# A three-part decoder layer on one core: two kinds of bfloat16 transposes by DMA, and work dealt out anew between the engines

## The edit

- The 16 transposes of x1_b and the xq transposes of batches 0 to 9 are issued by SyncE as DMA transposes from SBUF to SBUF. TensorE's part, the PSUM tiles and the copies out of them go; xq of batches 10 to 15 is transposed as before.
- The first normalisation (x1) of 12 batches goes from VectorE to ScalarE, which wants a shift (minus mean times root) that VectorE multiplies out. More results go to ScalarE in the same way.
- Seven late residual sums (IN_PSUM) are written back to the PSUM bank that they come from.
- The output of the cross attention lies in its bank in the order of the heads, so that it reads as the other tiles do.
- The order of all instructions and the PSUM tables are new; matmuls that use a part of the array's rows or columns stand closer together.

Calls of each step by engine:

| step | before | after |
|---|---|---|
| x1_b transpose | TensorE 16 (64 instructions) | DMA 16 |
| copy of x1T_b | ScalarE 15, VectorE 1 | none |
| xq transpose | TensorE 16 (32 instructions) | DMA 10, TensorE 6 |
| copy of xqT_s | ScalarE 14, VectorE 2 | ScalarE 6 |
| rounding of x1 to x1_b | ScalarE 12, VectorE 4 | ScalarE 16 |
| normalise_x1 | VectorE 16 | ScalarE 12, VectorE 4 |
| result | VectorE 12, ScalarE 4 | VectorE 6, ScalarE 10 |
| shift_of | VectorE 4 | VectorE 22 |
| ternary_above | VectorE 11, GpSimd 5 | VectorE 9, GpSimd 7 |
| copy_outT | ScalarE 16 | ScalarE 15, VectorE 1 |

```diff
+IN_PSUM = ((0, 0, 0, 0, 0, 0, 0, 0, 0, 0, 0, 0, 0, 0, 0, 0),
+           (0, 0, 0, 0, 0, 0, 0, 0, 0, 0, 0, 0, 0, 1, 1, 1),
+           (0, 0, 0, 0, 0, 0, 0, 0, 0, 0, 1, 0, 1, 0, 1, 1))
...
         def pv(n):
-            return p_out(n).rearrange("p s (g w) -> p s g w", g=GROUPS)
+            return p[OUT[n]][:].rearrange("p (h w) -> p h w", h=HEADS)
+
+        def residual(n, i):
+            if IN_PSUM[i][n]:
+                return pv(n)[:, :, 0:HD] if i == 1 else heads(p[(ATT, None, FFN)[i][n]][:, 0:DIM])
+            return heads((r1, r2, r3)[i][n % 2][:])
+
+        def attention(n):
+            return pv(n)[:, :, 0:HD] if IN_PSUM[1][n] else heads(att[n % 2][:])
...
+            def transpose_x1_b(n):
+                sp.dma_start_transpose(x1T_b[n % 2][:], x1_b[n % 2][:].rearrange("p h s -> p (h s)")).then_inc(x1T_b_in[n % 2], 16)
+
+            def transpose_xq(n):
+                sp.dma_start_transpose(xqT_s[n % 2][:], xq[n % 2][:]).then_inc(xqT_in[n % 2], 16)
...
+            sp.wait_ge(x1_b_done, 9)
+            transpose_x1_b(8)
+            sp.wait_ge(xq_done, 5)
+            transpose_xq(4)
+            sp.wait_ge(x1_b_done, 10)
+            transpose_x1_b(9)
+            load_vals(7)
...
-            def transpose_x1_b(n):
-
-                for g in range(GROUPS):
-                    last = nc.tensor.transpose(tile16(X1BT[n], GROUPS, TOK)[:, g, :],
-                                               x1_b[n % 2][:, GH * g:GH * (g + 1), :].rearrange("p h s -> p (h s)"),
-                                               ident_b[:])
-                last.then_inc(x1T_b_done, 1)
...
-                    last = nc.tensor.transpose(p_out(n)[:, g, :], outT_s[n % 2][:, g, :], ident_s[:])
+                    last = nc.tensor.transpose(pv(n)[:, g::GH, :], outT_s[n % 2][:, g, :], ident_s[:])
...
+            def normalise_x1(n):
+
+                nc.scalar.activation(x1[n % X1R][:, :, 0:HD], residual(n, 0), ACT.Identity,
+                                     bias=shift[0][n % 2][:], scale=rstd[0][n % 2][:]).then_inc(x1_done_act, 1)
...
-                nc.vector.scalar_tensor_tensor(out=r3[n % 2][:], in0=x2[n % 2][:], scalar=1.0,
-                                               in1=p[FFN[n]][:, 0:DIM], op0=ALU.mult, op1=ALU.add,
+                nc.vector.scalar_tensor_tensor(out=residual(n, 2), in0=heads(x2[n % 2][:]), scalar=1.0,
+                                               in1=heads(p[FFN[n]][:, 0:DIM]), op0=ALU.mult, op1=ALU.add,
                                                accum_out=total[2][n % 2][:]).then_inc(added[2], 1)
```

More of the change, by code:

```diff
@@ L208, in _ @@
+            load_xT(7)
+            sp.wait_ge(proj, 3)
+            load_xT(8)
+            load_vals(0)
+            load_vals(1)
             load_x(2)
             load_x(3)
[L210 to L217, removed]
+            load_keys(1)
@@ L218, in _ @@
+            load_vals(2)
+            load_keys(2)
+            load_vals(3)
+            load_keys(3)
+            sp.wait_ge(x1_b_done, 1)
+            transpose_x1_b(0)
             load_xT(9)
+            load_keys(4)
+            sp.wait_ge(x1_b_done, 2)
+            transpose_x1_b(1)
             load_x(4)
-            load_keys(0)
-            sp.wait_ge(proj, 5)
             load_xT(10)
             load_x(5)
-            sp.wait_ge(added[0], 1)
+            sp.wait_ge(x1_b_done, 3)
+            transpose_x1_b(2)
@@ L238, in _ @@
+            sp.wait_ge(x1_b_done, 4)
+            transpose_x1_b(3)
+            load_keys(6)
+            load_xT(15)
+            sp.wait_ge(x1_b_done, 5)
+            sp.wait_ge(approx, 3)
+            transpose_x1_b(4)
+            sp.wait_ge(xq_done, 1)
+            transpose_xq(0)
+            load_vals(5)
             load_x(8)
[L239 to L242, removed]
+            sp.wait_ge(x1_b_done, 6)
+            transpose_x1_b(5)
@@ new lines, in _ @@
+            sp.wait_ge(x1_b_done, 7)
+            transpose_x1_b(6)
+            load_x(14)
+            sp.wait_ge(xq_done, 3)
+            transpose_xq(2)
+            load_keys(8)
+            sp.wait_ge(out_ready, 1)
+            store(0)
+            sp.wait_ge(out_ready, 2)
+            store(1)
+            transpose_x1_b(7)
+            load_keys(9)
+            load_x(15)
+            load_vals(6)
+            sp.wait_ge(xq_done, 4)
+            transpose_xq(3)
+            sp.wait_ge(x1_b_done, 9)
@@ new lines, in _ @@
+            store(4)
+            sp.wait_ge(xq_done, 9)
+            transpose_xq(8)
+            load_vals(15)
+            store(5)
+            sp.wait_ge(x1_b_done, 16)
+            transpose_x1_b(15)
+            sp.wait_ge(xq_done, 10)
+            transpose_xq(9)
+            store(6)
+            sp.wait_ge(out_ready, 7)
+            store(7)
+            sp.wait_ge(out_ready_dve, 2)
+            store(8)
+            sp.wait_ge(out_ready, 8)
+            store(9)
+            sp.wait_ge(out_ready, 9)
@@ L421, in _ @@
             root(4, 0)
[L422 to L428, removed]
+            pool.wait_ge(straight, 8)
+            y_real(7)
+            pool.wait_ge(y_cos, 8)
+            y_imaginary(7)
+            pool.wait_ge(exps[3], 2)
+            mask(1, 3)
+            pool.wait_ge(exps[2], 2)
+            mask(1, 2)
             pool.wait_ge(var[0], 6)
@@ L482, in _ @@
             root(1, 1)
-            mask(4, 2)
-            mask(4, 3)
-            pool.wait_ge(exps[2], 6)
-            mask(5, 2)
+            mask(2, 2)
+            pool.wait_ge(x2_done, 2)
+            ternary_above(1)
+            pool.wait_ge(exps[0], 4)
+            mask(3, 0)
+            pool.wait_ge(exps[3], 4)
+            mask(3, 3)
+            pool.wait_ge(exps[2], 4)
+            mask(3, 2)
+            pool.wait_ge(exps[1], 4)
+            mask(3, 1)
+            y_real(9)
+            pool.wait_ge(var[0], 8)
+            variance(7, 0)
+            pool.wait_ge(straight, 11)
+            y_real(10)
+            pool.wait_ge(ve_done[0], 8)
+            root(7, 0)
+            y_imaginary(9)
+            pool.wait_ge(var[2], 1)
+            variance(0, 2)
+            pool.wait_ge(ve_done[2], 1)
+            root(0, 2)
+            pool.wait_ge(var[1], 3)
             variance(2, 1)
@@ L548, in _ @@
+            mask(7, 0)
+            mask(7, 1)
+            pool.wait_ge(x2_done, 6)
+            ternary_above(5)
+            pool.wait_ge(exps[2], 9)
+            mask(8, 2)
+            variance(4, 2)
+            pool.wait_ge(ve_done[2], 5)
+            root(4, 2)
+            pool.wait_ge(exps[1], 9)
+            mask(8, 1)
             pool.wait_ge(straight, 15)
             y_real(14)
-            pool.wait_ge(ve_done[2], 4)
-            root(3, 2)
-            mask(7, 2)
-            mask(7, 3)
@@ L554, in _ @@
-            root(5, 1)
+            pool.wait_ge(var[0], 13)
+            variance(12, 0)
+            pool.wait_ge(y_cos, 15)
+            y_imaginary(14)
+            pool.wait_ge(ve_done[0], 13)
+            root(12, 0)
+            mask(8, 3)
+            pool.wait_ge(var[1], 7)
+            variance(6, 1)
+            pool.wait_ge(ve_done[1], 7)
+            root(6, 1)
+            mask(8, 0)
+            pool.wait_ge(exps[0], 10)
+            mask(9, 0)
+            pool.wait_ge(exps[1], 10)
@@ L587, in _ @@
-            root(13, 0)
-            mask(9, 1)
+            mask(9, 3)
+            pool.wait_ge(var[1], 8)
+            variance(7, 1)
+            pool.wait_ge(ve_done[1], 8)
+            root(7, 1)
+            root(13, 0)
+            pool.wait_ge(var[2], 6)
+            variance(5, 2)
+            pool.wait_ge(exps[2], 11)
+            mask(10, 2)
+            y_imaginary(15)
+            pool.wait_ge(ve_done[2], 6)
+            root(5, 2)
+            pool.wait_ge(exps[1], 11)
+            mask(10, 1)
@@ L683, in _ @@
             root(10, 2)
+            pool.wait_ge(var[2], 12)
+            variance(11, 2)
+            pool.wait_ge(ve_done[2], 12)
+            root(11, 2)
             pool.wait_ge(var[1], 15)
@@ L742, in project @@
             def project(n):
-                for g in range(2):
+                for g in HALVES:
                     if n == 0:
@@ new lines, in _ @@
+            pe.wait_ge(xT_in[1], 48)
+            project(13)
+            pe.wait_ge(exps[0], 5)
+            attend(9)
+            pe.wait_ge(att_done, 4)
+            transpose_x1(5)
+            pe.wait_ge(added[0], 10)
+            pe.wait_ge(x1T_b_in[0], 64)
+            pe.wait_ge(exps[1], 5)
+            pe.wait_ge(keys_in[0], 32)
+            approximate(6)
+            pe.wait_ge(xT_in[2], 48)
+            project(14)
+            pe.wait_ge(maxed[3], 7)
+            pe.wait_ge(x1T_copied, 6)
@@ L1151, in _ @@
-            pe.wait_ge(maxed[3], 9)
-            cumulate(14)
-            weigh(6, 2)
+            pe.wait_ge(maxed[3], 9)
+            pe.wait_ge(xqT_in[0], 48)
+            feed_forward(4)
+            pe.wait_ge(masked[3], 7)
+            weigh(6, 3)
```

(332 more changed lines are left out.)

2423 lines of the change are left out of this document (1016 added, 1407 removed).

## What the kernel has to compute

```python
# 1: circular convolution attention, per head, by FFT
q, kv = x @ W_q.T, x @ W_kv.T                     # (B, S, H, hd)
qf, kvf = unit(fft(q)), unit(fft(kv))             # unit: divided by the norm over the head
x = layernorm(x + ifft(qf * cumsum(kvf, axis=1)).real @ W_o.T)
# 2: causal cross attention, q = x, k = v = ctx, softmax over keys, scale 1/4
x = layernorm(x + mha(x, ctx, ctx))
# 3: ternary feed-forward
x_q = where(x > 0.33, 0.5, where(x < -0.33, -0.5, 0))
w_q = where(w > 0.2, 0.6, where(w < -0.2, -0.6, 0))
x = layernorm(x + x_q @ (w_q + rram_variation).T)
```

## Where the time went without the edit

| | before |
|---|---|
| profiled execution | 160.63 us |
| its span, first to last instruction | 158.9 us |
| TensorE matmul busy | 142.3 us (90%) |
| VectorE busy | 140.4 us (88%) |
| ScalarE busy | 117.5 us (74%) |
| GpSimd busy | 99.2 us (62%) |
| DMA, 13,624 packets, 16.58 MB | mean 104 GB/s |
| chain that ended last | VectorE 42%, TensorE 30%, GpSimd 12%, ScalarE 8%, issue 5% |

### Its profile

One profiled execution on the slowest core, in us unless ns is written; L12 is line 12 of the kernel. 1 busy time (PEld: TensorE's weight loads), 2 busy tenths in 40 slices (PEclk: granted clock), 3 DMA queues, 4 the chain that ended last, 5 costly groups with the idle time before them and its releaser, 6 DMA issues.

```text
span 158.9 us, 4915 instructions
## 1 busy us (share of the span) xinstructions
PE 142.3 (90%) x1821; PEld 96.2 (61%) x1821; DVE 140.4 (88%) x428; ACT 117.5 (74%) x320; POOL 99.2 (62%) x210
## 2 busy tenths in 40 slices
PE   6999999999999999899999999987979899978450
PEld 2844566645777766468655767755747667865230
DVE  0148999999999998999989999999999899999872
ACT  3116566567996899956897898897968988988761
POOL 4000256141489178957777971999766998998742
PEclk9999999999999999999999999999999999999985
DMA  4968702398330123503058232032106011020222
GB/s 105 286 197 238 257 8 66 103 294 304 99 103 2 41 95 103 194 8 127 11 182 270 80 101 67 4 102 77 65 0 199 5 37 37 0 70 0 86 78 71
DMA packets 13624, 16.58 MB, mean 104 GB/s; under 512 B 1568, under 2 KB 9504, under 8 KB 13600
## 3 DMA queue, kind: packets, MB, share of 16 engines
q1 hardware_dynamic: 13600, 16.27, 32.5%
HBM read 14.16 MB, written 2.10 MB: 102 GB/s over the span
## 4 chain that ended last, share of the span: by engine, by line
DVE 42%; PE 30%; POOL 12%; ACT 8%; issue 5%; POOLq 0%; DVEq 0%
DVE x L2067 15%; PE p L747 13%; POOL rstd L349 5%; POOL probs L355 4%; PE p L767 3%; PE p L753 3%; DVE x L2048 3%; POOL ve L344 3%; ACT dev L1449 2%; ACT probs L1431 2%; DVE x L2053 2%; PE p L802 2%; PE p L718 2%; DVE xq L2062 2%; DVE r L2028 2%
## 5 line engine op out<-in xcount | busy, mean ns | idle before, releaser
L355 POOL TENSOR_SCALAR_AFFINE_SELECT probs<-probs 128x512 f32<-128x512 f32 x64 | 41.0, 659 | 4.9 <-ACT probs L1431 4.0
L2067 DVE TENSOR_REDUCE x<-p 128x4 f32<-128x512 f32 x64 | 41.2, 681 | 0.0
L1431 ACT ACTIVATE probs<-p 128x512 f32<-128x512 f32 x64 | 34.9, 603 | 4.8 <-PE p L802 4.8
L747 PE MATMUL p<-w_in,xT_s 128*128 128x512 f32 x64 | 30.2, 602 | 0.3 <-ACT w_in L1391 0.3
L349 POOL TENSOR_TENSOR rstd<-ve,power 128x1 f32<-128x1 f32 x48 | 28.2, 588 | 2.3
L1449 ACT ACTIVATE dev<-r,neg 128x256 f32<-128x256 f32 x48 | 24.3, 510 | 3.8 <-DVE neg L2040 3.2
L344 POOL TENSOR_SCALAR ve<-spread 128x1 f32<-128x1 f32 x48 | 11.1, 231 | 22.2 <-ACT dev L1449 19.4
L334 POOL TENSOR_TENSOR y<-y 128x112 f32<-128x112 f32 x16 | 6.8, 425 | 23.0 <-DVE y L2012 22.9
L802 PE MATMUL p<-x1T,keys 32*128 32x128 f32 x512 | 18.8, 283 | 2.4 <-DVE x L2067 1.7
L802 PEld LDWEIGHTS p<-x1T,keys 32*128 32x128 f32 x512 | 15.8, 186 | 7.4 <-issue 2.7
L809 PE MATMUL p<-probs,vals 128*32 128x128 f32 x512 | 19.8, 278 | 0.5 <-POOL probs L355 0.2
(11 more groups left out here) (75 smaller groups left out, 268.7 us busy)
## 6 DMA issues: line engine op xcount, KB each, us to landing
vals<-ctxV SPq DMA_DIRECT2D x16, 256.0 KB, 3.6
keys<-ctxK SPq DMA_DIRECT2D x16, 256.0 KB, 2.9
xT_s<-xT SPq DMA_DIRECT2D x16, 128.0 KB, 3.1
x_s<-x SPq DMA_DIRECT2D x16, 128.0 KB, 2.7
out<-res SPq DMA_DIRECT2D x16, 128.0 KB, 1.7
wq_s<-w_q SPq DMA_DIRECT2D x1, 256.0 KB, 2.7
wkv_s<-w_kv SPq DMA_DIRECT2D x1, 256.0 KB, 4.0
fw_s<-ffn_wT SPq DMA_DIRECT2D x1, 256.0 KB, 3.9
```

What stands on the lines that cost most here:

```text
L355: nc.gpsimd.affine_select(out=part, in_=part, compare_op=ALU.is_ge, fill=0.0, base=0, pattern=[[0, GH], [1, TOK]], channel_multiplier=-1). ...
L747: last = nc.tensor.matmul(p[PROJ[n]][:], xT_s[n % XR][:, g, :], w_in[:, g, :], start=(g == 0), stop=(g == 1))
L1431: nc.scalar.activation(probs[n % 2][:, c, :, :].rearrange("p g q -> p (g q)"), p[SCORES[n][c]][:], ACT.Exp, scale=HD ** -0.5).then_inc(exp ...
L2067: nc.vector.tensor_reduce(x1[n % X1R][:, c::GH, HD], p[APPROX[n][c]][:].rearrange("p (h k) -> p h k", h=GH), AX.X, ALU.max, negate=True).t ...
```

## On the chip

The kernel now needs 4.1% less time.

The kernel after the change takes 154.05 us (median of 4 runs, 153.54 to 155.0), the kernel before 160.71 us in the same session (4 runs, 160.65 to 160.84). The ratio is 0.9591, 95% interval 0.9567 to 0.9615: 6.7 us faster, and 0.15 us from the forecast 154.2. Medians here are over all runs of a kernel; ratios and intervals leave out a slow run, one more than 1.5% above the fastest of its kernel.

The account below looks back on a forecast made before the run. VectorE was taken to bound the kernel, TensorE close behind; both fall by 7 to 8 us, nearly all on the path, less about 1 us of transfer waits: 160.67 - 6.5 is about 154.2 us, between 150.5 and 161.0.

Parts of the forecast that it names:

- VectorE bounds the kernel, TensorE close behind: Kernel before: VectorE works 19.93 of 20 us from 100 to 120 us; busy 140.43 us, TensorE 142.33, span 158.9.
- the fall of both, 7 to 8 us, as nearly all on the path: Busy times of VectorE and TensorE: both fall by 7 to 8 us, and nearly all of it shortens the kernel.
- The sum of what leaves VectorE, less what comes: VectorE: normalisations, results and roundings leave, 18 shift products come, 6.4 us net; small copies and comparisons add about 1 us.
- For TensorE, scaled from 64 transposes to 84: TensorE: 64 bfloat16 transposes held it 6.2 us, so the 84 it loses hold about 8.1 us.
- The largest single term: VectorE: 12 of 16 normalisations of the first residual leave it, at 513 ns each, 6.2 us.
- what leaves VectorE is gained wherever it goes: Middle of the kernel: work leaving VectorE shortens it, as far as nothing else holds it up; ScalarE stays well under.
- About 1 us of waits on the new transfers: DMA transposes: about 1 us of the gain is taken off for waiting on them.
- The strongest way to the other side: SyncE's queue: 26 transposes in order, two buffers each; ten batches losing 1.2 us give about 165 us; slower overall 0.19.
- The forecast's reason against it: Between rounding and first use: some 20 VectorE instructions stand there, so a slow transpose could pass unseen.
- several times: DMA transpose: it could take several times a plain 128 KB load's 2.7 us to land and still pass unseen.
- the term for VectorE: VectorE: net relief of 6.4 us, plus about 1 us from small copies and comparisons.
- the one for TensorE: TensorE: relief of about 8.1 us from losing 84 bfloat16 transposes.

## Afterwards

### Why the prediction was right

The cause of the 6.7 us is work taken off TensorE and VectorE, both of which count, and not the new order as such. In the changed kernel, repeated matmuls that gave TensorE 5.0 of the 6.6 us back brought the time from 154.05 to 157.6 us; comparisons that nothing reads, which gave VectorE 5.6 of its 8.5 us back, brought it to 156.88 us; work of this kind on both, with the first normalisations back on VectorE and ScalarE's old load, brought it to 160.4 us, which is the 160.7 us of the kernel before within the interval (ratio 0.9929 to 1.0009). In that last run the transposing transfers stayed in, so what the order may gain and the transfers cost could still cancel there; no run parts the two.

What the order does for certain is hide the transfers. The transposes by DMA alone, put into the old order of the instructions, made the kernel 15.5 us slower, 176.17 us, with TensorE standing 14.7 us before operands that were still under way, in one wait of 4.9 us mostly because a transpose stood behind another in SyncE's queue; with transposes and transfers both left out, the same old order took 159.23 us. The new order leaves at least 4.1 us between a rounding and its use, the old one as little as 1.5 us, and a transposing transfer takes 3.0 us from issue to landing. The new order with the old work gains nothing measurable, and the lighter work in the old order was run for the transposes alone; what VectorE's relief would bring in the old order was not run. The order also has a part in TensorE's relief: without the same 84 transposes TensorE's busy time fell by 3.0 us in the old order and by 6.6 us in the whole change.

Point by point:

- "VectorE bounds the kernel, TensorE close behind": true of the kernel before, but too strong for what the change is worth. In the changed kernel each counts: 5.6 us of VectorE's busy time were worth 2.8 us and 5.0 us of TensorE's 3.55 us. Taking the fall of both, 7 to 8 us, as nearly all on the path came near: 4.2 us back on TensorE and 7.8 us back on VectorE together cost 6.35 us. In the old order, where VectorE stayed full (19.84 of 20 us in the middle), leaving out TensorE's transposes brought only 1.4 us, for 3.0 us less of its busy time.
- The sum of what leaves VectorE, less what comes, was 7.4 us and it measured 8.5 us (140.4 to 131.9); the shift products cost 213 ns instead of the 244 ns taken from four of them. For TensorE, scaled from 64 transposes to 84, it was 8.1 us and measured 6.6 us (142.3 to 135.7).
- The largest single term was the twelve normalisations moved to ScalarE. Put back on VectorE they cost 0.65 us for 2.3 us of VectorE's time, where comparisons had cost 2.8 us for 5.6; the intervals tell 0.65 us neither from nothing nor from the 1.2 us of that rate. That step of the argument, that what leaves VectorE is gained wherever it goes, is therefore not shown for this term. They take 605 ns on ScalarE and 513 on VectorE, and ScalarE, at 18.0 of 20 us from 100 to 120 us (16.6 before), has become nearly as full there; that the 5.2 us which ScalarE lost paid for part of VectorE's 2.3 us is a reading, not shown.
- "About 1 us of waits on the new transfers": the waits that can be read directly in the trace after are of this size. TensorE's matmuls stood 0.8 us before the transposed copy and 0.3 us before the transposed ternary values. In the chain of waits that ended last, SyncE's issues and the transfers have 12% of the changed kernel's span; what they cost beyond those waits stays open: no run took the transfers out of the new order.
- The strongest way to the other side, transfers in one queue that ten batches wait for, at 165 us, was a real mechanism: with the old order it came to 176 us, though not because a transfer takes far longer than a load (3.0 us beside 3.0 to 3.2), but because the old order left too little room. The forecast's reason against it, that some 20 VectorE instructions stand between rounding and use, was the step that carried it: in the trace after it is 13 to 30 of them, or 4.1 to 10.0 us. In the tightest batches 4.1 us is not the "several times" a plain load's 2.7 us that the forecast counted on, and one transfer took 5.1 us.

That the forecast came out within 0.2 us is in part luck: the term for VectorE was 1.1 us too small, the one for TensorE 1.5 us too large, and the share of each on the path was not known.

In the changed kernel one transfer was late all the same; the chain around it, in order of time (start us, us, what):

```profile
110.53 0.58 SPq L204
...
111.15 0.43 SPq L204
...
111.63 0.43 SPq L201
...
112.11 5.14 DMA x1T_b<-x_b
...
117.29 0.41 PE p L853 x15
```

Three loads of 256 KB (values, L204, and keys, L201) were issued in the 1.6 us before the transpose, and it landed after 5.14 us instead of the usual 3.0; TensorE had other work for most of that and stood 0.8 us. No engine waited for loads of keys or values in this trace, so they had time and the transpose had not, and one queue issues both in order. That the loads made it late was not tested.

### What to carry to other kernels

Where two engines are both nearly full, size a change by what each of them is relieved of, and do not count a microsecond of busy time as a microsecond of time: here it was worth 0.5 us on VectorE and 0.7 us on TensorE, in one kernel. Price work that only moves to another busy engine with care: here twelve moved normalisations were worth 0.65 us, which the runs do not tell from nothing. A transpose by DMA takes work off TensorE and off the engines that copy out of PSUM, but its consumer must stand further behind its producer: 1.5 us were too few here, and the order that carried the transfers leaves 4.1 us or more. With the consumers left in their old places, the transposes by DMA alone made the kernel 15.5 us slower. Before the run, compare the shortest distance in the old trace (1.5 us) with the landing time of a plain load of that size (2.7 us).

### What was not expected of the hardware

A transpose by DMA holds the issuing queue a median of 1.19 us (128x512) or 1.17 us (128x256), where a plain load of 128 or 256 KB in the same trace holds it a median of 0.43 to 0.44 us; between these two sizes the size hardly counts. The 26 transposes moved 19.02 - 16.27 = 2.75 MB in 25,184 - 13,600 = 11,584 packets, some 240 bytes each, and raised the queue's share of the 16 engines from 32.5% to 47.5%. On TensorE one transpose of 128x128 in bfloat16 took 220 ns, pipelined with its neighbours. The Trainium skill (VectorE: DVE Perf Modes, section "The three transpose paths") gives 390 ns for TensorE and 1309 ns for the DMA crossbar at that size; the 220 ns measured here decide for the first, and no run here shows a DMA transpose of 128x128, the smallest one (128x256) landing in 2.7 us.

Sums left in PSUM are not cheaper by themselves: in the trace after, the addition takes 428 ns into PSUM and 415 ns into SBUF, and reading its accumulator 139 ns and 80 ns. ScalarE's pass over such a sum is shorter from PSUM, 466 ns beside 515 ns. This part of the change, seven sums in all, was not run alone.
